# Differential attention in a macaron block: Wv first, 128-column value products

**Profile.** The page is one execution under the profiler, slowest core; times in us unless marked ns, Lnnn a source line. Parts: engine busy times, 40 slices in busy tenths (PEclk is TensorE's granted clock), DMA queues, the critical chain, the costliest instruction groups (busy, mean ns, idle before and its releaser), DMA issues.

```text
span 694.0 us, 16016 instructions
## 1 busy us (share of the span) xinstructions
PE 567.6 (82%) x3864; PEld 495.6 (71%) x3864; DVE 460.5 (66%) x1446; ACT 436.2 (63%) x1107; POOL 378.5 (55%) x467
## 2 busy tenths in 40 slices
PE   1764699999899778996899699786989998999900
PEld 1664699999899656665676567654689998998800
DVE  5578356645577598698679976956155755477656
ACT  3562466676566656847967685665477666787732
POOL 6277177003545147638833555676773677756633
PEclk9965699999999999999999999998899999999955
DMA  8522255323433001100000000021422233631051
GB/s 269 173 65 73 59 131 128 84 70 100 121 91 84 24 5 31 28 0 24 23 16 1 0 24 20 19 67 34 100 70 59 75 81 84 201 86 44 26 182 60
DMA packets 54249, 49.16 MB, mean 71 GB/s; under 512 B 9926, under 2 KB 45938, under 8 KB 53904
## 3 DMA queue, kind: packets, MB, share of 16 engines
q1 hardware_dynamic: 45312, 31.25, 16.7%
q0 software_dynamic: 8640, 16.87, 7.9%
q10 hardware_dynamic: 208, 0.02, 0.0%
HBM read 25.99 MB, written 23.02 MB: 71 GB/s over the span
## 4 chain that ended last, share of the span: by engine, by line
PE 51%; DVE 17%; issue 9%; POOL 8%; ACT 6%; DMA 4%; SPq 3%; ACTq 0%; DVEq 0%; POOLq 0%
PE banks L891 17%; PE banks L901 17%; PE banks L970 4%; POOL rows L448 4%; DVE nb L1483 4%; PE banks L884 2%; PE banks L823 2%; DVE scratch L1492 2%; PE banks L824 2%; PE banks L825 2%; POOL zb L459 1%; DVE st_r L1124 1%; ACT xn L568 1%; PE banks L869 1%; ACT rowbuf L568 1%
## 5 line engine op out<-in xcount | busy, mean ns | idle before, releaser
L901 PE MATMUL banks<-blocks,scratch 128*128 x1248 | 167.4, 278 | 4.2 <-DVE scratch L1261 2.8
L891 PE MATMUL banks<-scratch 128*128 128x128 f32 x1248 | 168.5, 279 | 1.1 <-ACT scratch L611 1.0
L1261 DVE TENSOR_SCALAR scratch<-banks,blocks 128x128 f32<-128x128 f32 x312 | 95.2, 346 | 111.7 <-PE banks L891 103.2
L901 PEld LDWEIGHTS banks<-blocks,scratch 128*128 128x128 f32 x1248 | 153.5, 194 | 5.9 <-issue 5.9
L891 PEld LDWEIGHTS banks<-scratch 128*128 128x128 f32 x1248 | 154.3, 195 | 2.9 <-issue 2.6
L448 POOL DMA_INDIRECT rows<-rowbuf,slot x96 | 96.8, 1009 | 45.1 <-issue 38.7
L605 ACT ACTIVATE scratch<-banks 128x128 f32<-128x128 f32 x156 | 43.5, 279 | 108.5 <-PE banks L884 108.5
L674 ACT ACTIVATE scratch<-banks,nb 128x1024 f32<-128x1024 f32 x64 | 71.2, 1114 | 62.9 <-DVE nb L1483 62.8
L459 POOL DMA_INDIRECT zb<-yrows,slot x64 | 65.7, 1027 | 77.4 <-DMA yrows<-scratch 43.3
L470 POOL DMA_INDIRECT results<-scratch x78 | 78.6, 1008 | 46.1 <-DVE scratch L1269 26.7
L618 ACT ACTIVATE scratch<-banks,blocks 128x128 f32<-128x128 f32 x312 | 97.0, 367 | 1.0 <-PE banks L891 1.0
(11 more groups left out here) (187 smaller groups left out, 868.2 us busy)
## 6 DMA issues: line engine op xcount, KB each, us to landing
scratch<-rows SPq DMA_DIRECT2D x156, 64.5 KB
yrows<-scratch SPq DMA_DIRECT2D x78, 64.0 KB, 1.9
rows<-padrows SPq DMA_DIRECT2D x34, 64.5 KB
x<-in_L_attn_x_dram SPq DMA_DIRECT2D x4, 512.0 KB, 6.0
scratch<-in_L_ffn_W_dram SPq DMA_DIRECT2D x1, 2048.0 KB, 19.3
rows<-rowbuf,slot POOLq DMA_INDIRECT x96
results<-scratch POOLq DMA_INDIRECT x78, 2.4
zb<-yrows,slot POOLq DMA_INDIRECT x64
```

The lines of the kernel that those rows point to most:

```text
L891: ins = pe.matmul(hT_at(T, c), staged(T, c), xT_of(T), start=True, stop=True)
L901: ins = pe.matmul(y_at(T), hT_of(T, c), blocks[:, W2_AT + c * D:][:, bass.ds(at, D)], start=(c == 0), stop=(c == FC - 1))
L1261: ins = dve.tensor_scalar(hT_of(T, c), hT_at(T, c), blocks[:, B1_AT + c:][:, bass.ds(at, 1)], 0.0, ALU.add, ALU.max)
```

**Old kernel.**

| what | value |
|---|---|
| median time of three runs | 695.83 us |
| profiled execution: time | 695.74 us |
| profiled execution: span | 694.0 us |
| TensorE busy (matmul) | 567.6 us, 82% |
| VectorE busy | 460.5 us, 66% |
| ScalarE busy | 436.2 us, 63% |
| GpSimd busy | 378.5 us, 55% |
| chain of work that ended last, TensorE | 51% |
| the same, VectorE | 17% |

**Computes.**

```python
def attention(x):                      # x: 4 batches x 1024 tokens x 128, layer-normed
    q1, q2 = split(x @ w_q12);  k1, k2 = split(x @ w_k12);  v = x @ w_v
    diff = softmax(q1 @ k1.T * scale) - lam * softmax(q2 @ k2.T * scale)
    out = diff @ v
    return out / sqrt(mean(out * out) + EPS) * 0.2

x = x + 0.5 * ffn(layernorm(x))        # mixture of 8 experts, top 2, hidden 512
x = x + attention(layernorm(x))
x = x + 0.5 * ffn(layernorm(x))
```

**Patch.** Wv is applied to a whole batch's normalised rows (turned to `xnT`) ahead of the probabilities, giving `vb`. Each query tile then takes eight products whose stationary operand is the turned difference and whose 128 moving columns are `vb`; they accumulate in bank 6. ScalarE copies each tile's result to `osb` and squares it; the division by the first map's row sum is folded into the scale that GpSimd computes. The turned differences have two buffers, one for each of two tiles. Value additions, statistics, copies of rows and transposes are laid over other tiles. The diff is cut to its core.

```diff
@@ -120,10 +120,13 @@
         tgtT = sum_r
         xmh, xml = sb("xmh", 2 * S, F32R), sb("xml", 2 * S, F32R)
         qkw, qkwT = xn[0][:, 0:4 * D], xn[0][:, 4 * D:8 * D]
-        scratch = sb("scratch", 5 * S + 2 * TB * QG * P)
+        scratch = sb("scratch", 13 * S)
         p1 = [scratch[:, i * S:(i + 1) * S] for i in range(3)]
         p2 = [scratch[:, (3 + i) * S:(4 + i) * S] for i in range(2)]
-        dT = [scratch[:, 5 * S + g * TB * QG * P:5 * S + (g + 1) * TB * QG * P] for g in range(2)]
+        ATT = 13 * S // 2
+        dT = [scratch[:, ATT + i * S:ATT + (i + 1) * S] for i in range(2)]
+        osb, osq, xnT = (scratch[:, ATT + i * S:ATT + (i + 1) * S] for i in range(2, 5))
+        xnb, vb = xn
         at = [0]
 
         def lent(n):
...
@@ -373,7 +371,6 @@
             pads(1, 0)
             group_ready(1, 0)
             sp.wait_ge(dT_ps, TB * BATCHES)
-            sp.wait_ge(ss_ready, GROUPS * (BATCHES - 1) + 1)
             for s in range(SLOTS):
                 if s == 30:
                     sp.wait_ge(counts_ready, 4)
@@ -473,11 +470,12 @@
 
             def value_scale(b, g):
 
-                pool.wait_ge(ss_ready, GROUPS * b + g + 1)
+                pool.wait_ge(ss_ready, TB * b + (g + 1) * QG)
                 part = slice(g * QG, (g + 1) * QG)
-                steps.then(pool.tensor_scalar(so[:, part], ss[:, part], OUT_GAIN / D, OUT_GAIN * EPS, ALU.mult, ALU.add))
-                steps.then(pool.tensor_tensor(so[:, part], so[:, part], nhalf[:, 0:QG], ALU.pow))
-                pool.tensor_tensor(so[:, part], so[:, part], r1[:, part], ALU.mult).then_inc(so_ready, 1)
+                steps.then(pool.tensor_tensor(so[:, part], l1[:, part], l1[:, part], ALU.mult))
+                steps.then(pool.tensor_scalar(so[:, part], so[:, part], OUT_GAIN * EPS, 0.0, ALU.mult, ALU.add))
+                steps.then(pool.tensor_tensor(so[:, part], so[:, part], ss[:, part], ALU.add))
+                pool.tensor_tensor(so[:, part], so[:, part], nhalf[:, 0:QG], ALU.pow).then_inc(so_ready, 1)
 
             for b in range(BATCHES):
                 rstd(b)
@@ -511,13 +509,15 @@
             for b in range(BATCHES):
                 last, after = b > 0, b < BATCHES - 1
                 for i in range(TB):
+                    if i == TB - 1:
+                        value_scale(b, 0)
+                    if last and i == 2:
+                        value_scale(b - 1, 1)
                     ratio(b, i)
                     if after and i == 1:
                         rstd(n)
                         n += 1
-                    if last and i == 2 + after:
-                        value_scale(b - 1, 1)
-                    if last and i == 3 + after:
+                    if last and i == 3:
                         rstd(n)
                         n += 1
                     if after and i == 5:
@@ -531,11 +531,9 @@
                         scatter(1, 0, ((6, 7, 8), (9, 10, 11), (12, 13, 14, 15))[i])
                     if b == 3 and i >= 4:
                         scatter(1, 1, range(4 * (i - 4), 4 * (i - 3)))
-                value_scale(b, 0)
             assert n == 4 * BATCHES - 1
-            scatter(1, BATCHES - 2, range(14))
             value_scale(BATCHES - 1, 1)
-            scatter(1, BATCHES - 2, range(14, PAIRS))
+            scatter(1, BATCHES - 2)
             for s in range(SLOTS):
                 send(s)
                 if s == STATS_AT:
...
@@ -640,26 +638,32 @@
                     act.wait_ge(xm_ps, 4 * b + m + 1)
                     act.activation(xmh[:, m * 512:(m + 1) * 512], bank(m), ACT.Copy).then_inc(xmh_sb, 1)
 
+            def copy_xnT_whole(b):
+
+                act.wait_ge(xnTl_sb, b + 1)
+                act.activation(xnT, banks[:, 4 * 512:6 * 512], ACT.Copy).then_inc(xnT_sb, 1)
+
+            def copy_v(b):
+
+                act.wait_ge(v_ps, b + 1)
+                act.activation(vb[:, :], banks[:, 4 * 512:6 * 512], ACT.Copy).then_inc(v_sb, 1)
+
             def dT_copy(b, i):
 
-                act.wait_ge(dT_ps, TB * b + i + 1)
-                if b and i % QG == 0:
-                    act.wait_ge(oT_ps, GROUPS * (b - 1) + i // QG + 1)
-                act.activation(dT[i // QG].rearrange("p (k q) -> p k q", k=TB)[:, :, (i % QG) * P:(i % QG + 1) * P],
-                               banks[:, 4 * 512:6 * 512].rearrange("p (k q) -> p k q", k=TB), ACT.Copy).then_inc(dT_sb, 1)
-
-            def o_copy(b, g):
-                act.wait_ge(oT_ps, GROUPS * b + g + 1)
-                act.activation(oT[g], bank(values_bank(b, g)), ACT.Copy).then_inc(oT_sb, 1)
-
-            def squares(b, g):
-
-                act.wait_ge(o_ps, GROUPS * b + g + 1)
-                for q in range(QG):
-                    i = g * QG + q
-                    ins = act.activation(oT[g][:, q * D:(q + 1) * D], bank(values_bank(b, g), q * P, (q + 1) * P), ACT.Square,
-                                         scale=r1[:, i:i + 1], accum_out=ss[:, i:i + 1])
-                ins.then_inc(ss_ready, 1)
+                t = TB * b + i
+                act.wait_ge(dT_ps, t + 1)
+                if t >= 2:
+                    act.wait_ge(o_ps, t - 1)
+                act.activation(dT[t % 2], banks[:, 4 * 512:6 * 512], ACT.Copy).then_inc(dT_sb, 1)
+
+            def take_o(b, i):
+
+                c = slice(i * D, (i + 1) * D)
+                act.wait_ge(o_ps, TB * b + i + 1)
+                if b:
+                    act.wait_ge(values_added, GROUPS * (b - 1) + i // QG + 1)
+                act.activation(osb[:, c], bank(6, 0, D), ACT.Copy)
+                act.activation(osq[:, c], bank(6, 0, D), ACT.Square, scale=(OUT_GAIN / D) ** 0.5, accum_out=ss[:, i:i + 1]).then_inc(ss_ready, 1)
 
             def attention(b, n):
 
@@ -669,6 +673,8 @@
                     act.wait_ge(nb_ready, 2 * t + m + 1)
                     if m == 0 and t >= 3:
                         act.wait_ge(dT_ps, t - 2)
+                    if m == 0 and b and i % QG == 0:
+                        act.wait_ge(so_ready, GROUPS * (b - 1) + i // QG + 1)
                     if m == 1 and t >= 2:
                         act.wait_ge(diff_ready, t - 1)
                     act.activation(pp, banks[:, 2 * m * 512:(2 * m + 2) * 512], ACT.Exp,
...
@@ -695,38 +699,44 @@
                     probabilities(i, 1)
                     if last and i == 0:
                         dT_copy(b - 1, TB - 1)
-                    if last and i == 2 + after:
-                        squares(b - 1, 1)
+                        take_o(b - 1, TB - 2)
+                    if last and i == 1:
+                        take_o(b - 1, TB - 1)
+                    if i == 1:
+                        copy_v(b)
                     if 2 <= i < TB - 1:
                         dT_copy(b, i - 2)
-                    if last and after and i == 2:
-                        o_copy(b - 1, 1)
+                    if 3 <= i:
+                        take_o(b, i - 3)
                     if b > 1 and i == 1:
                         copy_rows(1, b - 2)
                     if b > 1 and i == choose_tile(b) + 1:
                         gap(a - 1)
-                    if after and i == 2:
-                        normalise(lambda j: sum_r[:, j * D:(j + 1) * D], sum_r, n).then_inc(scaled, 1)
-                    if last and after and i == 5:
-                        make_rows(1, b - 1, n + after)
+                    if after and i in (2, 3):
+                        ins = normalise(lambda j: sum_r[:, j * D:(j + 1) * D], sum_r, n, halves_of(i - 2))
+                        if i == 3:
+                            ins.then_inc(scaled, 1)
+                    if last and after and i in (4, 5):
+                        make_rows(1, b - 1, n + 1, halves_of(i - 4))
                     if last and not after and i == 4:
                         make_rows(1, b - 1, n)
                     if after and i == 6:
                         make_xn(b + 1, n + after + last)
                 if after:
-                    o_copy(b, 0)
+                    copy_xnT_whole(b + 1)
                     if last:
                         copy_tgtT(a, 0)
                     copy_xm(b + 1)
-                    squares(b, 0)
-                else:
-                    o_copy(b, 0)
-                    gap(a)
-                    squares(b, 0)
-                    copy_rows(1, b - 1)
+                dT_copy(b, TB - 2)
+                take_o(b, TB - 3)
                 if last and after:
                     copy_tgtT(a, 1)
-                dT_copy(b, TB - 2)
+                if not after:
+                    gap(a)
+                    dT_copy(b, TB - 1)
+                    copy_rows(1, b - 1)
+                    take_o(b, TB - 2)
+                    take_o(b, TB - 1)
                 return n + 2 * after + last
 
             def weigh(f, tiles):
...
@@ -950,33 +956,32 @@
                 pe.wait_ge(diff_ready, t + 1)
                 if t:
                     pe.wait_ge(dT_sb, t)
```

(133 more changed lines are left out.)

**Outcome.** New time over old: 1.0045, so close to no change.

The changed kernel is slightly slower: 701.75 us median against 698.02 us for the kernel before, 27 runs of each. The ratio is 1.0045, with a 95% interval of 1.0024 to 1.0066. The ratios in this document compare executions in the chip's faster state only and are not exactly the quotients of the medians beside them. The profiled execution took 698.42 us with a span of 696.7 us, against 695.74 and 694.0 us before. The totals of the page hardly move: TensorE has 1.1 us less, ScalarE 7.9 us more, GpSimd 2.7 us more.

A forecast was written before the change was run, and what follows sets the result against it. The prediction took TensorE as nearest to full in attention, with VectorE's 54.41 us capping the gain. From 695.8 us it took 8 for waits and 7 for the earlier second stage, added 1: 682 us, 673 to 694 in 8 of 10 cases.

The forecast's parts named there:

- The second stage's steps start about 7 us earlier: After attention's last batch: only two value tiles, 3.56 us, follow the last transposes; second feed-forward steps start about 7 us earlier.
- A third of TensorE's 26.3 us of waits: In attention: value pieces of 1.78 us, one a tile, fill TensorE's waits for exponentials, giving back about 8 us.
- a cap: In attention's third batch: VectorE's busy time, 54.41 of 61.20 us, limits how much of TensorE's waits comes back.
- nearest to full: In attention's third batch: TensorE was taken as the fullest engine, busy 53.25 of 61.20 us.
- TensorE's arithmetic hardly changes: Value products in attention: 7.12 us for four tiles instead of 6.88, about 0.5 us a batch more.
- The sum's "+ 1": Last term of the forecast sum for the whole kernel: 1 us added after subtracting 8 and 7 us.
- Slower by way of ScalarE, 708 us: In attention: ScalarE waits for each tile's values; 0.6 us over 32 tiles costs 19 us against 7 saved.
- where 3 were estimated: ScalarE in attention: whole-width copies and copies beside squares add 3 us a batch, mostly in its waits.
- Slower at all: Whole kernel: the outcome that the change ends slower, given a chance of 0.11.

**Why the prediction was wrong.**

**Main cause of the measured time.** The second feed-forward stage got its early start and lost it at a wait: TensorE stood for 10.30 us, 2.44 before the change, for the last batch's normalised rows. Those need the reciprocal deviations of the layer norm, which GpSimd computes, and this step stood behind 16 scatters of rows and three sends of results in GpSimd's queue although VectorE's statistics were ready 8 us earlier. This is shown: with that one GpSimd step moved ahead of the last four scatters, and nothing else, the wait was 2.58 us and the kernel took 694.46 us against 700.58 for the kernel before, ratio 0.987 (0.9807 to 0.9933), where the change as made stands at 1.0045 (1.0024 to 1.0066). Moving the step ahead of the three sends in the kernel before gave 0.9976 (0.9934 to 1.0019), so the gain belongs to the early start that the change brought. From the start of the last exponential to the end of the span the kernel before took 222.9 us, the changed kernel 228.0, and the changed kernel with the step moved 219.0.

**The second stage's steps start about 7 us earlier, and the end comes 7 us earlier with them.** The first half was right. From the start of the last exponential to the third slot's row transpose (a slot is a tile of 128 rows for one expert) the kernel took 18.0 us (468.72 to 486.67) instead of 25.9 (471.11 to 497.03). The failing step is the sum: 7 us were subtracted from the end without asking what the stage waits for next. The stage needs the last batch's rows nine slots in, and these come from a chain over three engines (values added by VectorE, its statistics, GpSimd's step, ScalarE's normalising) that ended at nearly the same time in both kernels: TensorE went on at 516.73 us before and at 516.02 after. The trace of the kernel before gave a hint: there GpSimd's step waited 1.41 us for the statistics, so the work ahead of it in the queue was done only that much earlier.

**A third of TensorE's 26.3 us of waits, about 8 us, comes back in attention.** The waits for the exponentials fell by 9.9 us, to 16.4, but attention fell only from 230.3 to 228.9 us. The same attention code took 232.6 us in another run, and that of the kernel before 230.2; no gain is shown. The failing step is to take an engine's wait as time on the path because that engine is nearly full. With half of the value products left out attention stayed at 227.9 us; with VectorE's maxima over half of the columns it fell to 215.3, each in one execution. The products filled waits of an engine that VectorE's maxima keep waiting. The prediction named VectorE's busy time, 54.41 of 61.20 us in the third batch, as a cap; 2 us a batch do not reach it, and yet ScalarE still waited 53.6 us for the maxima in the changed kernel: a cap by busy time did not show that wait. In that same batch TensorE, which the prediction called nearest to full, was busy 53.25 us, less than VectorE.

**TensorE's arithmetic hardly changes.** Right: 32 pieces of 1.79 us are 57.3 us, where 16 halves of 3.44 were 55.0. TensorE's weight loads rose by 32 us in attention (143.7 to 176.0), but they overlap the products, and its busy time rose by only 3.4 us (197.1 to 200.5). The sum's "+ 1" stands for less than the 2 us that the prediction itself had worked out for this.

**Slower by way of ScalarE, 708 us.** The strongest way to end slower that the prediction named was that ScalarE waits for each tile's values ahead of its next exponential, 0.6 us in every tile. This was not the way. ScalarE waited 5.8 us in all for value products, its busy time in attention rose by 7.4 us (159.1 to 166.5), about 1.9 us a batch where 3 were estimated, and attention did not grow.

**Slower at all.** The profiled spans are 2.7 us apart: 5.1 us more from the last exponential on, less 1.4 us in attention and 1.0 us ahead of it. Behind the wait of 10.30 us TensorE had a granted clock of 0.51 from 516 to 521 us, and again lost clock behind a wait of 2.87 us at slot 39. The lead of 8.6 us ahead of the first wait became a lag of 1.2 us one slot behind it and of 3.4 us behind the second. The Trainium skill, page "TensorE: Matmul & The Clock Gate", section "What's actually happening", says that the clock has two levels, 1.2 and 2.4 GHz, the lower one when TensorE has been idle. The trace agrees: one slot's first products took 1.71 us behind the wait and 0.89 us elsewhere.

The Trainium skill, page "Perfetto Trace Analysis", section "Identifying the Most-Contended Engine", advises to optimise first the engine with the highest occupancy, TensorE being judged by its arithmetic rate and the busy share of its weight loads rather than that of its products. By that rule TensorE comes first here, with weight loads at 76%, while GpSimd, the least busy row of the profile's page at 55%, held the step on which the next stage waited. The next section of that page of the Trainium skill, "Optimization Strategy", advises to find the gaps on the engine of interest and what it is waiting on there. The trace agrees: followed from TensorE's 10.30 us gap over ScalarE's 8.2 us wait, this leads to GpSimd's step, which waits for nothing but its own queue.

**What to carry to other kernels.**

When a change lets a stage start earlier, follow that stage's own next inputs before counting the gain: find the first wait in it that the change does not move, and look in the queue of the engine that feeds it for work that stands ahead of the step. A step whose input has long been ready and that starts with no idle time in front of it is held by the order of its own engine's queue; moving it ahead can be enough, as it was here. And an engine's waits are worth time only if that engine paces the stage; taking work off one engine at a time shows which one does.

**What the runs showed of the hardware.**

Less work on TensorE went with a lower clock: in the one execution with half of the value products left out the granted clock was 0.88, 0.91 and 0.92 in the first three batches of attention, 0.97 with all of them, and of 28 us of products only 14.4 us of busy time went away. A saving measured by leaving out products can be understated in this way.

GpSimd's indirect scatters are a serial cost of its queue: in the changed kernel each took about 0.96 us and the next began 0.30 us later, so 16 of them held the queue from 484.43 to 504.93 us.

Equal waits did not always end at the same clock. Behind 2.44 us of waiting for the last batch's rows the kernel before kept 1.00 (517 to 521 us); behind the same 2.44 us the kernel before with GpSimd's step moved had 0.69 (514.5 to 520 us), and behind 2.58 us the changed kernel with it moved had 0.66 (515.3 to 520 us).
